# Weighted rows in PSUM for the pair sums, and key sums as columns, in a graph-attention and mixing layer

## The edit

For chunks 10 to 40, ScalarE writes the weighted rows 6 to 9 to two PSUM banks (4 and 6) and not back in place. VectorE adds these four to rows 0 to 3 by two instructions, each with one operand in SBUF and one in PSUM, and TensorE adds six rows (0 to 5). The sums of chunks 9 to 40 all go to bank 5. The sums of keys over nodes no longer come as two banks of 512 columns, the same in all 125 rows: each block writes eight columns of bank 3, one for 128 features, from products of one column. VectorE adds the five blocks, and TensorE spreads the result to all rows by eight products with the identity, copied out by VectorE. The broadcast of the reciprocal norms to 128 columns goes. Several semaphores of the set-up are merged into two, which count in the same order.

```diff
+PS_FROM, IN_PLACE = 10, 6
...
+        in_psum = lambda q: PS_FROM <= q < QC - 1
+        sum_bank = lambda q: 5 if PS_FROM - 1 <= q < QC - 1 else 5 + q % 2
+        sum_rows = lambda q: IN_PLACE if in_psum(q) else G // 2
+        def weighed(j):
+            return ps[(4, 6)[(j - IN_PLACE) // 2]][:, HID * (j % 2):HID * (j % 2) + HID]
...
                 for j in range(G):
+                    if in_psum(q) and j == IN_PLACE:
+                        act.wait_ge(part_sums, q)
                     for h in range(H):
                         m = XL[:, r, j, h * DH:h * DH + DH]
-                        last = a.mul(m, m, sc[:, r, j, h:h + 1])
+                        to = weighed(j)[:, h * DH:h * DH + DH] if in_psum(q) and j >= IN_PLACE else m
+                        last = a.mul(to, m, sc[:, r, j, h:h + 1])
...
-                TT(x[:, 0:5], x[:, 0:5], x[:, 5:10], ALU.add).then_inc(part_sums, 1)
+                if in_psum(q):
+                    for j in (0, 2):
+                        last = TT(x[:, j:j + 2], x[:, j:j + 2], ps[4 + j][:, :].rearrange("p (j f) -> p j f", j=2), ALU.add)
+                    last.then_inc(part_sums, 1)
+                else:
+                    TT(x[:, 0:5], x[:, 0:5], x[:, 5:10], ALU.add).then_inc(part_sums, 1)
...
-                dve.wait_ge(g_pe, 2 * b)
-                v.tensor_copy(rkb, two[:, :, None].to_broadcast([PR, 2, 128])).then_inc(rk_ready, 1)
...
-                    for h in range(2):
-                        at.add(TS(gbc[:, 512 * h:512 * h + 512], ps[3 + h][0:PR, :], 1.0 / N, None, ALU.mult))
+                    at.link(RED(gsum[:, :], ps[3][:, 0:KD * NB].rearrange("p (b c) -> p c b", b=NB), AXX, ALU.add))
+                    TS(gsum[:, :], gsum[:, :], 1.0 / N, None, ALU.mult).then_inc(g_dve, 1)
+                for h in range(2):
+                    if u == NORM_STEPS[-1] + 8 + 2 * h:
+                        dve.wait_ge(g_wide, h + 1)
+                        v.tensor_copy(gbc[:, 512 * h:512 * h + 512], ps[3][0:PR, :]).then_inc(g_dve, 1)
...
                 if q >= 2:
-                    pe.wait_ge(o_ready, 2 + q - 1)
+                    pe.wait_ge(o_ready, 2 + q - (q < PS_FROM - 1))
                 pe.wait_ge(part_sums, q + 1)
-                chain(ps[5 + e % 2][:, 0:HID], [(ident[:, :], XL[:, (q + 2) % RING, j, 0:HID]) for j in range(G // 2)]).then_inc(sums, 1)
+                chain(ps[sum_bank(q)][:, 0:HID], [(ident[:, :], XL[:, (q + 2) % RING, j, 0:HID]) for j in range(sum_rows(q))]).then_inc(sums, 1)
...
-                for i in range(2):
-                    t = 2 * b + i
-                    for h in range(2):
-                        last = mm(ps[3 + h][:, :], rkb[:, i, :], Kt[:, t % 4, 512 * h:512 * h + 512], start=t == 0, stop=t == T - 1)
-                    last.then_inc(g_pe, 1)
+                for c in range(KD):
+                    last = chain(ps[3][:, KD * b + c:KD * b + c + 1],
+                                 [(Kt[:, t % 4, 128 * c:128 * c + 128], nk[:, t:t + 1]) for t in (2 * b, 2 * b + 1)])
+                last.then_inc(g_pe, 2)
+            def wide_sums(h):
+                pe.wait_ge(g_dve, h + 1)
+                for c in range(4 * h, 4 * h + 4):
+                    last = mm(ps[3][0:PR, 128 * (c % 4):128 * (c % 4) + 128], gsum[:, c:c + 1].to_broadcast([128, PR]), ident[:, :], start=True, stop=True)
+                last.then_inc(g_wide, 1)
```

More of the change, by code:

```diff
@@ L187, in gps_layer @@
         rq = sb("rq", [PR, T])
-        rkb = blk[0:PR, 6096:6352].rearrange("p (t r) -> p t r", t=2)
+        gsum = sb("gsum", [128, KD])
         lnv = sb("lnv", [PR, 2, 8])
@@ L232, in gps_layer @@
         tab_ready = sem("tab_ready"); tab_stored = sem("tab_stored")
[L233 to L236, removed]
+        search_pe = sem("search_pe"); rows_marked = sem("rows_marked"); search_dve = sem("search_dve");
+        index_ready = sem("index_ready")
         wd_ready = sem("wd_ready"); var_ready = sem("var_ready"); std_ready = sem("std_ready")
@@ L248, in gps_layer @@
         xb_here = [sem("xb_here0"), sem("xb_here1")]; mix_pe = sem("mix_pe"); kq_act = sem("kq_act")
-        kv_dve = sem("kv_dve"); nk_act = sem("nk_act"); rk_ready = sem("rk_ready"); g_pe = sem("g_pe")
+        kv_dve = sem("kv_dve"); nk_act = sem("nk_act"); rk_ready = sem("rk_ready"); g_dve = sem("g_dve"); g_wide = sem("g_wide"); g_pe = sem("g_pe")
         q_stored = [sem("q_stored0"), sem("q_stored1")]; ssq_sum = sem("ssq_sum"); nq_act = sem("nq_act")
@@ L645, in take_sum @@
                     to = RH[:, q, 0:HID]
-                a.copy(to, ps[5 + q % 2][:, 0:HID]).then_inc(o_ready, 1)
+                a.copy(to, ps[sum_bank(q)][:, 0:HID]).then_inc(o_ready, 1)
             def key(n):
@@ L849, in tables @@
                 TT(xr[:, :, HID + H:], lin[:, 2], lin[:, 3], ALU.add).then_inc(tabs_ready, 1)
-            dve.wait_ge(rms_pe, 1)
+            dve.wait_ge(search_pe, 1)
             at.add(v.tensor_copy(rmsw[:, :], ps[3][:, 0:KD]))
@@ L854, in _ @@
             row_factors(0)
-            dve.wait_ge(rows_found, 1)
+            dve.wait_ge(search_pe, 2)
             for i in range(RK):
@@ L858, in _ @@
                 last = TT(less[:, c], ps[5 + i][0:PR, 0:c.stop - c.start], nrow[0:PR, c], ALU.is_lt)
-            last.then_inc(less_ready, 1)
+            last.then_inc(search_dve, 1)
             at.wait()
@@ L871, in _ @@
             dve.sem_inc(wlin_ready)
-            dve.wait_ge(edges_counted, 1)
+            dve.wait_ge(search_pe, 3)
             v.memset(ix[:, 2, T:], float(E))
-            v.tensor_copy(ix[:, 2, 0:T], ps[3][0:PR, 0:T]).then_inc(first_edges, 1)
-            dve.wait_ge(first_edges, 1)
+            v.tensor_copy(ix[:, 2, 0:T], ps[3][0:PR, 0:T]).then_inc(search_dve, 1)
+            dve.wait_ge(search_dve, 2)
             first = ix[:, 2, 0:T]
@@ L886, in _ @@
             at.link(TS(ix[:, 5, 0:T], ix[:, 5, 0:T], 0.5, None, ALU.is_gt))
-            dve.wait_ge(next_edges, 1)
+            dve.wait_ge(search_pe, 4)
             at.link(TT(ix[:, 6, 0:T], ps[3][0:PR, 16:16 + T], first, ALU.is_gt))
-            TT(ix[:, 7, 0:T], ix[:, 5, 0:T], ix[:, 6, 0:T], ALU.mult).then_inc(unaligned, 1)
+            TT(ix[:, 7, 0:T], ix[:, 5, 0:T], ix[:, 6, 0:T], ALU.mult).then_inc(search_dve, 1)
             row_stats(1)
@@ L892, in _ @@
             at.link(TT(ix[:, 8, 0:T], ix[:, 4, 0:T], ix[:, 5, 0:T], ALU.add))
-            dve.wait_ge(unaligned_sums, 1)
+            dve.wait_ge(search_pe, 5)
             at.add(v.memset(ix[:, 9, 0:T], 0.0))
@@ L908, in _ @@
             TT(hitA[:, :, QC:], hitA[:, :, 0:QC], ix[:, 7, 0:T, None].to_broadcast([PR, T, QC]), ALU.mult)
-            TT(hitB[:, :, QC:], hitB[:, :, 0:QC], ix[:, 7, 0:T, None].to_broadcast([PR, T, QC]), ALU.mult).then_inc(hits, 1)
+            TT(hitB[:, :, QC:], hitB[:, :, 0:QC], ix[:, 7, 0:T, None].to_broadcast([PR, T, QC]), ALU.mult).then_inc(search_dve, 1)
             at.link(TT(thr[:, :], ix[0:1, 12, 1:T], cols[0:1, 1:T], ALU.add))
@@ L915, in _ @@
             v.tensor_copy(slot_i[:, :], slot_t[:, :])
-            dve.wait_ge(group_counts, 1)
+            dve.wait_ge(search_pe, 6)
             at.link(TT(uns[:, 0], gid[:, :], ps[3][:, 64 + QC:64 + 2 * QC], ALU.subtract))
@@ L1000, in key_scales @@
                 at.link(TS(two, two, 1e-12, None, ALU.max))
-                at.link(v.reciprocal(two, two))
-                dve.wait_ge(g_pe, 2 * b)
-                v.tensor_copy(rkb, two[:, :, None].to_broadcast([PR, 2, 128])).then_inc(rk_ready, 1)
+                v.reciprocal(two, two).then_inc(rk_ready, 1)
             def segment_maxima():
@@ L1334, in _ @@
             pe.wait_ge(ld_small, 16)
-            nc.tensor.transpose(ps[3][:, 0:KD], rms8, ident[0:KD, 0:KD]).then_inc(rms_pe, 1)
+            nc.tensor.transpose(ps[3][:, 0:KD], rms8, ident[0:KD, 0:KD]).then_inc(search_pe, 1)
             pe.wait_ge(rows_marked, RK)
@@ L1339, in _ @@
                 last = chain(ps[5 + i][0:PR, 0:c.stop - c.start], [(rows_f[:, k, :], in_row[:, k, c]) for k in range(RK)])
-            last.then_inc(rows_found, 1)
+            last.then_inc(search_pe, 1)
             transpose_rows(0)
-            pe.wait_ge(less_ready, 1)
+            pe.wait_ge(search_dve, 1)
             for t in range(T):
@@ L1345, in _ @@
                 last = chain(ps[3][0:PR, t:t + 1], [(less[:, nodes], onesb[:, 0:1])] + [(passed_row[:, k, nodes], row_len[:, 0:1]) for k in range(RK)])
-            last.then_inc(edges_counted, 1)
+            last.then_inc(search_pe, 1)
             pe.wait_ge(wd_ready, 1)
             hidden(0)
-            pe.wait_ge(first_edges, 1)
-            chain(ps[3][0:PR, 16:16 + T], [(shiftA, ix[:, 2, 0:T]), (shiftB, ix[:, 2, 1:T + 1])]).then_inc(next_edges, 1)
-            pe.wait_ge(unaligned, 1)
+            pe.wait_ge(search_dve, 2)
+            chain(ps[3][0:PR, 16:16 + T], [(shiftA, ix[:, 2, 0:T]), (shiftB, ix[:, 2, 1:T + 1])]).then_inc(search_pe, 1)
+            pe.wait_ge(search_dve, 3)
```

(9 more changed lines are left out.)

## The computation

```python
def _L0_gnn_ref(x, edge_index, rms_w, W_down, Wl, Wr, att, W_up):
    ...
    xl = (x @ Wl).reshape(n, H, D)
    xr = (x @ Wr).reshape(n, H, D)
    msg = xl[src] + xr[dst]
    act = jnp.where(msg > 0, msg, NEG_SLOPE * msg)
    e = jnp.einsum('ehd,hd->eh', act, att)
    m = jax.ops.segment_max(e, dst, num_segments=n)
    p = jnp.exp(e - m[dst])
    denom = jax.ops.segment_sum(p, dst, num_segments=n)
    alpha = p / (denom[dst] + 1e-16)
    out = jax.ops.segment_sum(alpha[..., None] * xl[src], dst, num_segments=n)
    ...
def _L0_mix_ref(x, W_q, W_k, W_v):
    ...
    global_feat = jnp.sum(K * V, axis=1, keepdims=True) / C
    return Q * global_feat
```

## The kernel as it stood

| what | before |
|---|---|
| median time | 1243.7 us |
| the profiled execution's own time, and its span | 1245.29 us, 1243.4 us |
| busy over the span: TensorE / VectorE / ScalarE / GpSimd | 1092.8 / 762.1 / 606.9 / 578.1 us |
| busy in the stretch of 120 us from 360 us on: TensorE / VectorE / ScalarE / GpSimd | 111.10 / 100.12 / 92.98 / 92.74 us |
| granted TensorE clock in that stretch | 0.94 of full speed |
| GpSimd's gathers waiting for TensorE's sums, 120 to 730 us | 4.9 us in 12 waits, the longest 1.6 us |
| TensorE's sums waiting for VectorE's pair sums, 240 to 730 us | 37.7 us in 11 waits, the longest 8.1 us |

### One profiled run, no edit

The page is one execution under the profiler, slowest core; times in us unless marked ns, Lnnn a source line. Parts: engine busy times, 40 slices in busy tenths (PEclk is TensorE's granted clock), DMA queues, the critical chain, the costliest instruction groups (busy, mean ns, idle before and its releaser), DMA issues.

```text
span 1243.4 us, 12537 instructions
## 1 busy us (share of the span) xinstructions
PE 1092.8 (88%) x3366; PEld 605.7 (49%) x3366; DVE 762.1 (61%) x1142; ACT 606.9 (49%) x2165; POOL 578.1 (46%) x579
## 2 busy tenths in 40 slices
PE   6897488999889899977998987859999988999995
PEld 4786244555444454443554543324566545444442
DVE  6641888788888888887887956675454441122111
ACT  1446687887887778877887973201000000111110
POOL 0376777777777777777777700000000032222210
PEclk9899699999889899989998986569999989999998
DMA  9767355544344444448766556403332212322221
GB/s 219 231 210 247 104 150 159 161 127 124 110 128 126 115 127 123 124 126 272 242 216 179 148 182 181 155 24 115 116 110 100 72 34 82 100 84 84 84 85 46
DMA packets 77423, 168.56 MB, mean 136 GB/s; under 512 B 23220, under 2 KB 39804, under 8 KB 77355
## 3 DMA queue, kind: packets, MB, share of 16 engines
q0 software_dynamic: 40448, 87.71, 25.2%
q1 hardware_dynamic: 36349, 79.53, 19.5%
q10 hardware_dynamic: 558, 0.52, 0.1%
HBM read 134.89 MB, written 34.32 MB: 136 GB/s over the span
## 4 chain that ended last, share of the span: by engine, by line
PE 47%; POOL 20%; DVE 15%; issue 10%; DMA 4%; DVEq 2%; ACT 1%; ACTq 0%; POOLq 0%
PE ps L1291 37%; POOL arena L481 17%; PE ps L1403 6%; DMA XR<-xr_tab,nidx 4%; DVE arena L969 2%; DVE arena L968 2%; DVE sc L970 2%; POOL XR L485 2%; DVEq L1060 2%; DVE arena L986 1%; DVE blk L1111 1%; PE ps L1502 1%; PE ps L1311 1%; PE ps L1299 1%; DVE arena L1066 1%
## 5 line engine op out<-in xcount | busy, mean ns | idle before, releaser
L481 POOL DMA_INDIRECT arena<-xl_tab,TAB x420 | 406.5, 968 | 132.4 <-issue 123.7
L1403 PE MATMUL ps<-WT,blk 128*125 128x512 f32 x960 | 423.2, 595 | 1.6 <-ACT WT L566 1.2
L636 ACT ACTIVATE arena<-arena,sc 128x64 f32<-128x64 f32 x1680 | 405.5, 333 | 1.4
L1403 PEld LDWEIGHTS ps<-WT,blk 128*125 128x125 f32 x960 | 181.6, 190 | 216.3 <-issue 211.4
L1291 PE MATMUL ps<-WT,blk 128*125 (+3 forms) x632 | 250.7, 552 | 8.3 <-DVE arena L1186 3.3
L1291 PE MATMUL ps<-arena,ident 128*128 128x256 f32 x420 | 123.3, 451 | 66.2 <-DVE arena L986 66.2
L1291 PEld LDWEIGHTS ps<-WT,blk 128*125 128x125 f32 x632 | 116.2, 191 | 129.7 <-issue 122.1
L1291 PEld LDWEIGHTS ps<-arena,ident 128*128 128x128 f32 x420 | 93.6, 227 | 106.5 <-issue 70.2
L968 DVE TENSOR_TENSOR arena<-arena,ps 128x2560 f32<-128x2560 f32 x42 | 118.5, 2821 | 1.4
L969 DVE SCALAR_TENSOR_TENSOR arena<-arena,ps 128x2560 f32<-128x2560 f32 x42 | 118.5, 2820 | 1.4
L970 DVE TENSOR_REDUCE sc<-arena 128x40 f32<-128x2560 f32 x42 | 118.4, 2820 | 1.4
(11 more groups left out here) (284 smaller groups left out, 965.7 us busy)
## 6 DMA issues: line engine op xcount, KB each, us to landing
blk<-xnT_d SPq DMA_DIRECT2D x20, 500.0 KB, 7.0
WT<-in_L_ffn_w_dram SPq DMA_DIRECT2D x4, 2048.0 KB, 17.1
arena<-xl_tab,TAB POOLq DMA_INDIRECT x420, 2.8
o_d<-oo SPq DMA_DIRECT2D x40, 128.0 KB, 1.9
xnT_d<-WT SPq DMA_DIRECT2D x5, 1000.0 KB
q_d<-wraw SPq DMA_DIRECT2D x10, 500.0 KB
arena<-q_d SPq DMA_DIRECT2D x10, 500.0 KB
arena<-in_x_dram SPq DMA_DIRECT2D x10, 500.0 KB
```

What stands on the lines that cost most here:

```text
L481: g.indirect_dma_start(XL[:, r, j, :], None, xl_tab[:, :], bass.IndirectOffsetOnAxis(TAB[:, q, j:j + 1], 0)).then_inc(xl_here[r], 16)
L636: last = a.mul(m, m, sc[:, r, j, h:h + 1])
L1403: last = mm(ps[n % 3][0:PR, :], XB[i % 2][:, c, :], wt[:, w, c, half], start=c == 0, stop=c == KD - 1)
```

## Measured

New time over old: 0.9895, so faster.

The changed kernel takes 1230.7 us (median of four runs, 1223.87 to 1235.65) against 1244.0 us. The ratio is 0.9895 with a 95% interval of 0.9849 to 0.9941: about 1% faster, clear of noise. The four runs scatter over 12 us; the kernel before scatters over 1.3 us in the four runs beside them, and over 6.2 us in 25 later ones (1239.82 to 1245.99). The profiled execution took 1228.35 us, with a span of 1226.5 us.

A forecast was written before the change was run, and what follows sets the result against it. GpSimd's indirect DMAs were taken to set the end of the gather stage, with TensorE over 90% busy. Up to 20 us freed less 10 us of grown waits gave 10 us gained: 1234 us, range 1223 to 1245.

The forecast's parts named there:

- The PSUM operand frees GpSimd, up to 20 us.: Gather stage: giving the pair sum of 31 chunks a PSUM operand shortens GpSimd's DMAs, gaining up to 20 us.
- VectorE gains nothing to speak of.: VectorE's pair sum in the gather stage: two 512-element sums for one of 1280, with no gain to speak of.
- ScalarE's new wait ends early; its writes are no matter.: ScalarE's weighted rows: its new wait, in front of the seventh row, ends long after the previous pair sum; no size given.
- TensorE pays 32 us, and GpSimd's waits grow to 10 to 15 us.: Gather stage: 32 us more TensorE work mostly fits its waits; GpSimd's waits grow from 4.9 to 10 to 15 us.
- The sixth row: TensorE's sum per chunk takes six rows for five: 0.46 us per chunk, 14 us over 31 chunks.
- the key sums: TensorE's key sums as columns: 32 passes per block for 8, about 6.5 against 3.6 us, 15 us over five blocks.
- the price of a pass: Each one-column key-sum pass on TensorE was priced at the 0.2 us of a 256-column pass.
- its worst case: One-column passes and longer sums make TensorE the limit, with a lower clock after each block; about 1248 us.
- The widening: TensorE's step that spreads the summed keys to all rows: 3 us more TensorE work.
- Slower, 1248 us, if TensorE becomes the limit.: Gather stage: TensorE limits, every fourth chunk waits, the whole gain is eaten; about 1248 us, chance of slower 0.14.

## Looking back

### Why the prediction was right, and where it was not

**The main cause.** The change is faster by 13 us because VectorE's pair sum no longer holds up GpSimd, which issues eleven indirect DMAs per chunk without pause and so sets the length of the gather stage. Before, a DMA instruction that started inside the pair sum (1.48 us, both operands in SBUF) lasted until 0.13 us before its end and then its own 0.95 us; over 42 chunks that cost 30.6 us. After, from chunk 12 on, nothing is left of it, and GpSimd's instructions are 23.2 us shorter in all. The stage's length is 577.5 us for 462 instructions at 1.25 us, plus this hold, plus GpSimd's waits for TensorE: 609.5 us before and 594.9 us after, and so within 0.3 us in six further kernels. With the four rows put back in SBUF and the rest of the change kept, one sum of 1024 elements made 1244.9 us, no faster than before (1243.8 us beside it).

On this the Trainium skill, "SBUF — State Buffer", section "Who interferes with whom", says that a VectorE instruction with two SBUF inputs contends with a GpSimd instruction that reads SBUF, and that with one input there it does not. GpSimd's gathers read their indices from SBUF (`TAB`, `nidx`), and the trace agrees: 0.94 us beside the sums with an operand in PSUM, 1.63 us where 0.80 us were left of one without. It also says that whoever issues first gets the port pair and the other blocks fully. The trace agrees for GpSimd, which is held for what is left of VectorE's instruction less 0.13 us, but not for VectorE: 34 pair sums began while a DMA instruction ran, and they took 1.473 to 1.492 us, against 1.479 to 1.483 us for six others.

**"The PSUM operand frees GpSimd, up to 20 us."** The size was right (23.2 us in all) and the reason was incomplete. The change did three things to the pair sum: it made it shorter (1024 elements for 1280), cut it in two, and moved one operand to PSUM. In chunks 12 to 41 the hold was 23.2 us before, 15.1 us with one shorter sum in SBUF, 5.6 us with two in SBUF, and nothing with the operand in PSUM. So some 18 of 23 us come without PSUM. The prediction read the long instruction and the operand side by side and took the operand for the whole cause; it did not ask how much of VectorE's instruction was left when GpSimd's began. The shares of single steps are from one profile each and move with where the DMA falls; that the split alone works does not hang on them: in the kernel before, with the pair sum in three instructions and all else as it was, the hold fell from 30.6 to 7.1 us and the time to 1219.6 us (ratio 0.9821, 0.9779 to 0.9862).

**"VectorE gains nothing to speak of."** Right for its busy time: 1.27 us for two sums against 1.48 us, and 8 us less of 762 over the span. But making the sum shorter and cutting it in two was no detail for GpSimd, as said.

**"ScalarE's new wait ends early; its writes are no matter."** The writes are no matter: with ScalarE writing to PSUM but VectorE reading from SBUF (which leaves the weights of four rows out of the sums) the kernel took 1238.9 us, with both in SBUF 1239.4 us. The wait itself was not tested by a run of its own.

**"TensorE pays 32 us, and GpSimd's waits grow to 10 to 15 us."** The waits came out as foretold, 13.1 us with the usual gaps and 9.8 us without (1.3 us before). The sixth row cost what was foretold, 0.43 us a chunk (2.75 against 2.32 us), and most of the new work did go into TensorE's waits for pair sums, which fell from 37.7 to 10.7 us. The term that was mis-sized is the key sums: 32 one-column passes took 3.8 to 4.7 us a block and not 6.5 us (0.12 to 0.15 us a pass), 2.9 us more over the five blocks than before. But behind each block the next product took 8.6 to 10.0 us in place of 7.03 us, as the granted clock fell to 0.71 to 0.82 during it; that is 12.8 us more over the five. The two make 15.7 us against 15 us foretold. That the sum came out is luck: the price of a pass was too high, and the clock, which the prediction had kept for its worst case, made up for it. The widening took 3.2 us, as foretold, but the prediction did not ask what it would wait for: TensorE stood 2.58 us for VectorE's copy of the bank in front of its second half, and one of GpSimd's two new waits (4.3 us without the gap) stands behind that. The other (5.5 us) stands behind the last block of key sums; the four earlier blocks made GpSimd wait nowhere. That the key sums and the widening matter was shown twice: both alone, added to the kernel before, made 1248.1 us, 4.3 us slower, with waits of 10.4 us; and cutting the passes from 32 to 4 in the changed kernel (which leaves seven eighths of the key sums out) made 1222.8 us, with waits of 5.3 us. No run takes the widening out, so its share is read from the rows alone.

On the clock, the Trainium skill, "TensorE: Matmul & The Clock Gate", section "What's actually happening", says that the slower state is the default and that activity releases it; the trace agrees where TensorE had stood 8.07 us in the kernel before: the clock was at its lower level from 586.2 to 596.3 us, and a chunk's sum took 4.60 us in place of 2.32 us. It also fell around all five blocks of one-column passes of the changed kernel, though TensorE's row shows no idle time there; the rows do not show what made it fall.

**"Slower, 1248 us, if TensorE becomes the limit."** Not for the change as a whole. The clock did fall around each block, but TensorE's lateness took only 8.5 us of the 23.2 us freed, in two waits and not at every fourth chunk. For the key sums alone, without the relief of GpSimd, 1248 us is what came.

**The time.** 20 - 10 gave 1234 us; 23.2 - 8.5 is what the traces show, and the median is 1230.7 us. The scatter of 12 us between runs was not foreseen, and its cause is open: the two waits may differ from run to run, but the kernel before with its pair sum in three instructions, whose waits were 0.8 us, scatters over 10 us as well.

### What to carry to other kernels

Where GpSimd's DMA issues set the pace, look at each of its long instructions for the VectorE instruction that was running when it began, and at how much of that one was left. Cut long VectorE instructions that have both operands in SBUF into short ones before you move operands to PSUM: here one such edit with 0.14 us more VectorE time per chunk brought 24 us. The move, which needed banks, a sixth row and another form of the key sums, brought 13 us: both ended with the same hold (7.1 and 7.7 us, the latter all in the chunks that the change leaves out), but the move had 9.8 us of waits for TensorE against 0.8 us. Count one-column products at more than their own time: those behind them may run at the lower clock. And for each step put on a full engine, ask what it waits for there, since all work behind it waits too.

### What the runs showed of the hardware that was not expected

- A DMA instruction of GpSimd (0.95 us) that begins inside a VectorE sum with both operands in SBUF is longer by what is left of that one instruction less 0.13 us (39 of 41 in the kernel before): 1.33 us at 1.46 us left, 0.13 us at 0.26 us left. A second such sum, right behind, does not hold it: 0.16 us longer where 0.90 us of two sums were left. Begun before the sum or within 0.01 us of its start, it is not held.
- Inside a sum with one operand in PSUM it is not held: 29 met one, with up to 0.66 us left, and none was longer than 0.95 us.
- VectorE's sum is not longer when a DMA instruction of GpSimd is already running: 1.473 to 1.492 us in 34 cases.
- Around 32 one-column passes with weights of 125 x 128 the granted clock fell in eight of ten blocks (all five of the changed kernel, three of five with the key sums as columns alone), although TensorE shows busy throughout: 1.00 before, 0.77 during, 0.75 after in one of them, and the product behind took 9.44 us against 7.03 us. In the other two it stayed at 1.00, the passes took 3.63 us and the product 7.11 us, the same as after 4 passes.
